# A routed mixture kernel: index of a half batch computed before the attention output is turned, its row buffer kept across phases, the last rows sent ahead of block 0's results

### What is the reference?

```python
# layer 1, sa..gb: rows of silu(c) @ wmod, one set per batch
h = _layernorm(x) * (1 + ca) + sa
x = x + ga * _L1_attn_ref(h, ...)        # softmax(q k^T / sqrt(8)) v, then @ out_w.T + out_b
h = _layernorm(x) * (1 + cb) + sb
# _L1_ffn_ref(h):
P = softmax(h @ Wg)                      # 8 experts
mask = one_hot(top_k(P, 2)).sum(-2)
P_norm = P * mask / ((P * mask).sum(-1) + 1e-9)
he = gelu(einsum('bsd,edf->ebsf', h, W1) + b1)     # F = 512
y_e = einsum('ebsf,efd->ebsd', he, W2) + b2
y = einsum('ebsd,bse->bsd', y_e, P_norm)
x = x + gb * y
```

### What was edited?

Five edits. `parcel`, which holds the half batch's rows, and a new `half_index_kept` for its slots are allocated in `build` and live through the expert phase. In the last half unit VectorE locates the half batch's slots before it normalises the output of the unit before (it did so after), and the early plan stays after. GpSimd no longer waits for the half batch's 8 sends at the end of the attention phase; it waits for the earlier sends before it issues them, and SyncE waits for the 8 before it fetches block 0's rows. SyncE issues block 0's weights ahead of that wait, and later weights one block ahead of the rows. In the expert phase GpSimd issues the last half batch's 8 sends ahead of the results of block 0, not behind them.

```diff
@@ phase_attention
-        parcel = tmp("parcel", [P, 6 * F1])
@@
         whole, first = Routing(k, ph, "early", TB, space, wide), Routing(k, ph, "half", GT, parcel[:], wide)
+        first.index = half_index
@@ gpsimd
                 weigh(B - 1)
+                pool.wait_ge(s_sent, POOL_SENDS[B - 1])
                 send(B - 1, 0, 2 * GT)
-                pool.wait_ge(s_sent, POOL_SENDS[B])
@@ vector, unit u
                     if u == LAST + 6:
                         shift(B - 1)
+                    if u == LAST + 7:
+                        locate(B - 1)
                     if u:
                         normalise(u - 1)
+                    if u == LAST + 7:
+                        dve_have(k, chain_r, z, first.rank[0:1, GT, :], True)
+                        dve_plan(k, chain_r, z, 0, EARLY)
                     if u == LAST + 6:
                         choose(B - 1)
-                    if u == LAST + 7:
-                        locate(B - 1)
-                        dve_have(k, chain_r, z, first.rank[0:1, GT, :], True)
-                        dve_plan(k, chain_r, z, 0, EARLY)
@@ phase_experts1, sync
+                weights(0)
+                sp.wait_ge(s_rest, POOL_SENDS[B])
                 for n in range(EARLY):
                     token_rows(n)
-                    weights(n)
+                    if n + 1 < EARLY:
+                        weights(n + 1)
@@ gpsimd
                 pool_features(k, pool, chain, r, b)
-                results_of(0)
                 pool.wait_ge(s_chosen, count(DVE_CHOICES, B, "pick"))
                 pool_weights(k, pool, chain, r, tile0)
                 pool.wait_ge(s_chosen, count(DVE_CHOICES, B, "index"))
+                pool.wait_ge(s_rest, POOL_SENDS[B])
                 for i in range(2 * GT):
                     pool_send(k, r, rows, i, s_rest)
-                for n in range(1, NB):
+                for n in range(NB):
                     results_of(n)
@@ build
+        parcel, half_index = k.sb("parcel", [P, 6 * F1]), k.sb("half_index_kept", [P, 2, GT], U32)
```

More of the change, by code:

```diff
@@ L1314, in pe_ranks, with phase_attention @@
     return nc.tensor.matmul(dst[:, 0:(n + 1) * E], k.all_one[:], earlier, start=False, stop=True, skip_group_check=True)
-def phase_attention(k, V, C, part, dram, bufs, s_store, s_begin, s_slot, packed, rows, s_pads, before, route_w, signals, taken, plan):
+def phase_attention(k, V, C, part, dram, bufs, s_store, s_begin, s_slot, packed, rows, s_pads, before, route_w, signals, taken, plan, parcel, half_index):
     nc = k.nc
@@ L2157, in build @@
             phase_attention(k, V, C, part, (q_dram, k_dram), bufs, s_store, s_begin, s_slot, packed, rows, s_pads, before, route_w,
-                            signals, taken, plan)
+                            signals, taken, plan, parcel, half_index)
         phase_experts1(k, C, rows, packed, results, plan, taken, before, route_w, signals)
```

### What did one profiled run look like?

How to read it: one execution, slowest core, us unless ns; L and a number is a source line. 1 busy time by engine, 2 the same in 40 slices (tenths; PEclk the granted TensorE clock), 3 DMA queues, 4 the chain that set the end, 5 groups by cost and what they waited for, 6 DMA issues and landing times. The chain is left out here.

```text
span 1375.5 us, 23479 instructions
## 1 busy us (share of the span) xinstructions
PE 1140.3 (83%) x8582; PEld 547.0 (40%) x8582; DVE 1055.7 (77%) x1702; ACT 888.5 (65%) x1621; POOL 467.9 (34%) x626
## 2 busy tenths in 40 slices
PE   3475599999664999999998999989999896869990
PEld 3343256666440233333332332323323232658880
DVE  4586855766488999998898988999988982667763
ACT  3342344444360898898787887878978785758870
POOL 2211225545550122320403302224022074276663
PEclk9796789999885899999999999999999998889995
DMA  4993100000065132230101100102000011668855
GB/s 154 409 408 142 47 0 1 0 0 0 8 225 189 40 117 96 91 117 32 26 25 34 55 25 25 35 18 83 25 3 2 2 46 66 230 241 288 273 170 184
DMA packets 51100, 135.12 MB, mean 98 GB/s; under 512 B 9946, under 2 KB 16242, under 8 KB 46896
## 3 DMA queue, kind: packets, MB, share of 16 engines
q1 hardware_dynamic: 34912, 81.11, 17.2%
q10 hardware_dynamic: 10064, 39.85, 7.3%
q0 software_dynamic: 6016, 12.74, 2.6%
HBM read 62.87 MB, written 72.25 MB: 98 GB/s over the span
## 5 line engine op out<-in xcount | busy, mean ns | idle before, releaser
L1730 DVE TENSOR_REDUCE halfmax<-p_m 128x2 f32<-128x1024 f32 x512 | 601.0, 1219 | 53.3 <-PE p_m L1562 47.9
L1715 ACT ACTIVATE prob<-p_s 128x512 f32<-128x512 f32 x1024 | 551.9, 595 | 115.8 <-PE p_s L1578 95.5
L1589 PE MATMUL p_out<-prob,Vs 128*32 128x256 f32 x4096 | 336.1, 401 | 23.9 <-ACT xn L1678 16.1
L1562 PE MATMUL p_m<-K,Q 48*128 48x512 bf16 x1024 | 210.4, 408 | 47.6 <-DVE halfmax L1730 31.4
L1578 PE MATMUL p_s<-Q,K 51*128 51x512 bf16 x1024 | 214.8, 391 | 1.3 <-DMA Q<-mrows 1.0
L1589 PEld LDWEIGHTS p_out<-prob,Vs 128*32 128x32 f32 x4096 | 82.3, 109 | 204.8 <-issue 120.0
L1562 PEld LDWEIGHTS p_m<-K,Q 48*128 48x128 bf16 x1024 | 49.8, 93 | 252.4 <-issue 141.9
L869 POOL TENSOR_TENSOR mid_parts<-hT,mid_parts 128x512 fp32r<-128x512 f32 x64 | 82.8, 1294 | 107.3 <-ACT mid_parts L794 106.8
L2029 POOL DMA_INDIRECT results<-scaled,index x92 | 96.4, 1048 | 52.3 <-DVE scaled L2069 28.4
L807 ACT ACTIVATE xn<-p_g 128x512 f32<-128x512 f32 x64 | 38.2, 597 | 101.5 <-PE p_u L752 101.5
L1578 PEld LDWEIGHTS p_s<-Q,K 51*128 51x128 bf16 x1024 | 84.2, 95 | 42.1 <-ACT prob L1715 21.3
(11 more groups left out here) (416 smaller groups left out, 1813.1 us busy)
## 6 DMA issues: line engine op xcount, KB each, us to landing
slot_rows<-fill ACTq DMA_DIRECT2D x1, 33800.0 KB, 89.0
w_ring<-packed_weights SPq DMA_DIRECT2D x23, 1026.5 KB, 5.4
got<-slot_rows SPq DMA_DIRECT2D x23, 520.0 KB, 5.9
packed_weights<-parcel SPq DMA_DIRECT2D x8, 1024.0 KB, 5.0
Q<-q_parts SPq DMA_DIRECT2D x64, 96.0 KB
K<-k_parts SPq DMA_DIRECT2D x64, 96.0 KB
parcel<-in_L_ffn_W SPq DMA_DIRECT2D x16, 256.0 KB, 5.4
q_parts<-part SPq DMA_DIRECT2D x4, 768.0 KB, 4.9
```

Of the source, the lines that this page charges most:

```text
L1562: last = nc.tensor.matmul(pair_of(("top", u, n))[:, par * GN:(par + 1) * GN], Q[rows_of, q, pair, at:at + P], K[rows_of, q, pair, kh * GN: ...
L1589: last = nc.tensor.matmul(p_out[32 * h:32 * h + 32, part * HQ:(part + 1) * HQ], Vs[:, quad(u) % 2, kt, h, :], prob[:, kt % 2, h, part * HQ ...
L1715: nc.scalar.activation(prob[:, kt % 2, h, :], score_tile(4 * kt + h)[:, :], ACT.Exp).then_inc(s_exp, 1)
L1730: nc.vector.tensor_reduce(halfmax[:, u % 2, n, :], pair_of(("top", u, n))[:, :].rearrange("p (a s) -> p a s", a=2), AX_X, ALU.max).then_in ...
```

### How fast was the old version?

| what | value |
|---|---|
| time, median of 3 runs (lowest, highest) | 1378.95 us (1378.04, 1381.58) |
| the profiled execution, its own time / span | 1377.28 / 1375.5 us |
| PE (TensorE) busy in the span | 1140.3 us, 83% |
| DVE (VectorE) busy | 1055.7 us, 77% |
| ACT (ScalarE) busy | 888.5 us, 65% |
| POOL (GpSimd) busy | 467.9 us, 34% |
| stretch 1152 to 1165 us: PE busy / granted clock | 2.81 us / 0.71 |
| stretch 1165 to 1178 us: PE busy / granted clock | 8.30 us / 0.50 |
| stretch 1222 to 1230 us: PE busy / granted clock | 0.38 us / 0.52 |
| stretch 1230 to 1340 us: PE busy / granted clock | 109.62 us / 0.99 |

### Faster or slower?

New time over old: 0.9954, so close to no change.

The changed kernel takes 1373.07 us (median of 6 runs, 1372.01 to 1375.63) against 1380.04 us for the kernel before in the same comparison (1378.04 to 1381.58). The ratio is 0.9954, 95% interval 0.994 to 0.9968: about 6.3 us less (the two medians differ by 7.0). The profiled execution's span is 1370.6 us.

What follows compares the result with a forecast made beforehand. The prediction took GpSimd alone to hold the kernel between the phases and TensorE to be nearly always busy from block 7; 1378.95 - 5.5 + 0.7 = 1374.2 us, range 1371.5 to 1377.3.

Steps and rivals of the forecast that it cites:

- GpSimd alone holds the barrier: Between attention and expert phase: only GpSimd holds the kernel; VectorE, last of the others, begins its drain at 1156.5 us.
- move the sends forward by 4.6 us: End of attention phase: with the slots' four steps moved ahead, weighing and sends come 4.6 us earlier.
- took 5.5 us between 4.6 and 6.2: GpSimd's drain before the expert phase: done 6.2 us earlier if it keeps 4.6 us, 4.6 if it includes the landing.
- 0.7 us for block 0's rows behind 1 MB of weights: Start of expert phase: block 0's rows queue behind its weights, charged 0.7 us beyond the free delay.
- 1.3 us of delay that are free: Block 0: transposes ended at 1172.06, split began at 1173.36 behind layer norm statistics, so 1.3 us of delay cost nothing.
- moving the last half batch's weighing only moves VectorE's hold to an earlier block: Expert phase: GpSimd's weighing, which holds VectorE up, only moves to an earlier block; no gain counted.
- the earlier sends buy nothing: Expert phase, last half batch: no gain, since block 7's rows wait for the plan at 1221.92, sends issued by 1219.71.
- From block 7 on the shift reaches the end: Late expert phase: TensorE is nearly always busy from block 7, so the whole shift reaches the kernel's end.
- the sum forecast, 4.8 us: Whole kernel: 5.5 us won at the barrier less 0.7 us charged for block 0's rows.

### Why the prediction's time held while one step failed and two terms were too small

The main cause of the gain is that GpSimd, the last engine at the barrier between attention and experts, arrives 6.39 us earlier. From the copy of the half batch's ranks to the expert phase's first matmul it was 25.41 us and is 19.02. Two edits make it up, and each was put back alone: with the slots computed late again the distance was 23.74 us, so the early slots give 4.72; with the wait for the landing put back it was 20.67, so dropping it gives 1.65. Together 6.37 of the 6.39 us.

Point by point:

- The prediction said that GpSimd alone holds the barrier, and that the slots, done 5.7 us after their ranks, could be ready early enough to move the sends forward by 4.6 us. Right: from the ranks' copy the last send starts 4.72 us earlier. The prediction left open whether GpSimd's drain keeps its 4.6 us or also takes in the landings, and took 5.5 us between 4.6 and 6.2. The drain kept it: it ended 4.61 us after the last issue, and 4.64 us after the wait where that was put back. The term was too small by 0.9 us.
- It charged 0.7 us for block 0's rows behind 1 MB of weights, on top of 1.3 us of delay that are free. The step was right in kind and too small. From the expert phase's first matmul, block 0's transposes ended 2.63 us later than before, 1.3 us of it was free as said, and block 0's split started at 9.35 us, not 7.99. Part of the delay is that SyncE issues the rows 1.2 us later, behind the weights' issue; from their issue to their use they took 6.0 us, and at most 4.7 before. Block 1's split came another 1.13 us later, a cost that the prediction had no term for: TensorE's clock. In the changed kernel all twelve of block 0's matmuls ran at 1.2 GHz, 0.43 us apart, and block 0's split to block 1's took 7.53 us; in the kernel before the last five ran at 2.4 GHz, 0.23 us apart, and it took 6.40. With only the old order of fetches put back the two stretches came back to 7.98 and 6.62 us, and the plan was 2.3 us earlier. Over the five kernels with the new order block 0's split came at 8.72 to 9.35 us, so the wait alone costs 0.7 to 1.4 us, and the next stretch took 6.40 to 7.73 us, so the clock's part of it can be nothing. Together the first matmul to block 1's split was 15.2 to 16.9 us, and 14.4 and 14.6 in the two with the old order: the sign of the cost holds in all seven, but 2.3 us is near its upper end. The Trainium skill, in DMA: Bandwidth & Descriptors, section Queues, rings and completion order, says that each DMA engine consumes a queue's descriptors in ring order. By that the half megabyte of rows starts behind the weights; the trace agrees, with rows issued at 1162.55 us and first used at 1168.59, where the kernel before issued them first, at 1166.35, and used them at 1171.00 without a wait.
- It said that moving the last half batch's weighing only moves VectorE's hold to an earlier block. That step failed. Before, GpSimd's 3 us of weighing stretched a VectorE subtraction with both inputs in SBUF from 0.68 to 3.44 us. After, the weighing still has such a subtraction beside it, but that takes only 1.08 us; the VectorE steps beside it that read PSUM keep their 0.68 us. In the two kernels with the long hold the weighing, issued behind block 0's results, started 0.55 and 0.58 us after the subtraction; in the five with 1.08 us it was released by an earlier VectorE step and started 0.50 to 0.52 us before it. The change was not aimed at this difference of about 1 us, so what it brings is luck. No run moved the weighing's start alone, so that the start decides it is not shown by itself. From block 1's split to the plan it is 41.99 us with the weighing behind block 0's results (41.97 when only that order was put back) and 39.80 to 39.93 us in every kernel with it ahead, also in the one where the 8 sends stayed late. That is 2.1 us gained. The Trainium skill, in SBUF — State Buffer, section Who interferes with whom, has a VectorE instruction with two SBUF inputs contend with a GpSimd one that reads SBUF, and one with at most one SBUF input not (outside certain modes); the trace agrees with 3.44 against 0.68 us.
- It said that the earlier sends buy nothing, since block 7's rows wait for the plan. Right up to the plan: with the sends late and the weighing early the stretch stayed at 39.80 us, and the issue of block 7's rows was not held up. That one profile reached block 7 0.8 us later than the changed kernel, and the cause is open.
- From block 7 on the shift reaches the end: its transposes came 4.59 us earlier (1225.03 against 1229.62), which is the 6.0 us of the stretches less the 1.41 us by which this execution was late at the ranks' copy, and the span is 4.9 us shorter.

So the sum forecast, 4.8 us, was made of terms that missed and partly cancelled: +0.9 at the barrier, -1.8 at the start of the expert phase, +2.1 from the weighing. The traces give 6.0 us up to the plan, and the times 6.3 us (4.4 to 8.3 by the interval). That the time of 1374.2 us came within 1.2 us of the measured 1373.07 is luck in part: the forecast counted from 1378.95 us, and the kernel before measured 1380.04 in the comparison.

### What carries over to other kernels?

At a barrier, follow the last engine's work back to the oldest value it could have started from: 4.7 us lay in the order of two independent pieces on an idle engine. When a second transfer is put ahead of the one that the next step needs, its issue and its length can land in front of that step: with the first fetch back in front the plan came another 2.3 us earlier in these traces. When GpSimd's elementwise work moves, look at the VectorE rows beside it one by one: those that read PSUM kept their 0.68 us here, one with two SBUF inputs took 1.08 or 3.44 us, and the two cases differed by about 1 us in when the GpSimd work started.

### What did the hardware show that was not expected?

GpSimd's drain at the end of a block with indirect sends ended 4.6 to 4.7 us after the last issue or the last wait, and didn't shorten when the landings were already in.

The held subtraction started 0.55 us before the first weighing instruction in the kernel before (1205.80 and 1206.35) and 0.58 us before it with block 0's results put back ahead of the weighing, and still took until almost the end of the fourth. The Trainium skill, in SBUF — State Buffer, section SBUF: two separate sides, says that whichever starts first keeps the shared port pair for the whole instruction, and by that GpSimd should have waited; the measurement decides, with the reservation that the records of GpSimd's spans are rough. In the five kernels where the weighing started first, the subtraction ended while GpSimd had two of its four instructions to go. Why VectorE was held across several instructions in the other two, no run here shows.

TensorE's granted clock rose from 1.2 to 2.4 GHz at 12.3 us after the expert phase's first matmul in the kernel before, at 13.0, 13.1, 14.9 and 15.2 in four of the experiments, and not before 16 us in the fifth and in the changed kernel. The gaps in TensorE's work differ among them, and nothing run here tells what sets the moment.
